# Handing over between row chunks in a leaky-score graph attention: one PSUM bank at a time, score rows turned two steps earlier, row maxima spread differently

## The chip, the cores and the metric

The kernel runs on one core of a Trainium2 chip. The metric is the device time of one execution in microseconds (us), the median of several runs; lower is better. The engines that matter here are PE (TensorE: matmuls and transposes), ACT (ScalarE), DVE (VectorE) and POOL (GpSimd).

## The reference, cut to what matters

Four graph layers follow each other on `x` (2048 nodes, 256 features) with one adjacency matrix `adj` (2048 x 2048); each adds its result to `x`. The change touches the third, a graph attention with leaky scores:

```python
def _L2_gnn_ref(adjacency, features, W, attn):
    h = features @ W
    a1 = attn[:OUT_F, 0]
    a2 = attn[OUT_F:, 0]
    s1 = h @ a1
    s2 = h @ a2
    e = jax.nn.leaky_relu(s1[:, None] + s2[None, :], negative_slope=ALPHA)
    e = jnp.where(adjacency > 0, e, NEG_BIG)
    attention = jax.nn.softmax(e, axis=1)
    h_prime = attention @ h
    return jax.nn.elu(h_prime)
...
h = jnp.maximum(_layernorm(x, axis=-1), 0.0)
x = x + _L2_gnn_ref(adj, h, L2_gnn_W, L2_gnn_attn)
```

The layer before it is a neighbour mean, the one after it an eight-head attention that keeps only the largest score of a row.

## The kernel before, in words

The program is ten stages; `stage_end` makes all engines meet between two stages. The stage of the change (`l2_tensor`, `l2_scalar`, `l2_vector`, `l2_pool`) computes scores transposed: keys on partitions, 512 queries in the free dimension. There are C = 4 chunks of 512 queries and T = 16 key tiles of 128, so NT = 64 steps n, with chunk c = n // 16 and key tile j = n % 16. The program order is written out by hand for every engine, each engine runs its own list in order, and counting semaphores tie them together (`A.sim`, `A.lo`, `A.taken` and so on).

One step n goes through five stations:

- PE `scores(n)`: three matmuls into two of the PSUM banks 4 to 7 (banks 4 and 5 for even n, 6 and 7 for odd n; lines 1082, 1084, 1086). They need the chunk's score rows `shifts` and the banks free again (`A.sim` at n - 1).
- ACT `over(n)` (line 1145) reads one of the two banks, then DVE `joined(n)` (line 1223) adds the other bank and raises `A.sim`.
- ACT takes the exponential twice, once in single precision (line 1155) and once in half precision (line 1160).
- DVE `low(n)` (line 1227) keeps what half precision lost and raises `A.lo`.
- PE `sums(n)`: twelve matmuls (lines 1096 to 1098), three for each of the four query tiles t. Tile t sums in PSUM bank t over the 16 key tiles of the chunk.

PE issues `scores(n + 3)` and then `sums(n)`. ACT issues exp(n), the half-precision exp(n), then `over(n + 2)`.

Three things happen around a change of chunk:

- `shift_columns` on POOL computes 15 small operations (lines 1030 to 1045) for the next chunk, once DVE has found 8 row maxima for it with `nearest_half` (line 1210, one of 24 pieces during the loop, placed by the table `MAX_AT`: the key is the step, the value is the piece; pieces 0 to 7 serve chunk 1, 8 to 15 chunk 2, 16 to 23 chunk 3).
- `rows(c)` on PE turns these columns with four transposes into bank 4 (line 1071), and `rows_kept(c)` on ACT copies them to `shifts` (line 1124).
- `take(c)` on ACT copies the finished sums out of banks 0 to 3 (line 1130). The next chunk's first `sums` may not write them before. Then DVE `rates`, ACT `elu` and DVE `elu_sum`, `elu_kept` finish the chunk's four tiles at steps j around `ELU_AT` = 4, 7, 10, 13 of the next chunk.

Of the kernel before, what the change touches and what calls it, by code (L numbers as in the profile page):

```python
# [8 lines left out]
ACT = mybir.ActivationFunctionType  # L9
# [12 lines left out]
N, D, H = 2048, 256, 8  # L22
DH = D // H
T = N // P
# [3 lines left out]
TC = CH // P  # L28
# [38 lines left out]
def adjacency_net(nc, x, adj, weights, attn, b_nb, b_line, we, be, out, stop):  # L67
    with ExitStack() as ctx:
# [3 lines left out]
        def sem(name):  # L72
            return ctx.enter_context(nc.semaphore(name))
# [56 lines left out]
        psum = ctx.enter_context(nc.psum_tensor("psum", [P, 8, CH], F32))  # L130

        def tp(b, dt=F16):
            return psum[:, 2 * b:2 * b + 2, :].rearrange("p a b -> p (a b)").bitcast(dt)
# [819 lines left out]
        def l1_pool(pool):  # L953
# [15 lines left out]
            for i in range(T):  # L969
# [7 lines left out]
        NT = C * T  # L977
# [6 lines left out]
        sums2 = at(A_XB, [TC, D + 1], F32)  # L984
# [20 lines left out]
        s2_out, span_ok, near_ok = sem("l2_s2_spread"), sem("l2_span"), sem("l2_near")  # L1005
        nearest_ok, pool_step, shift_ok = sem("l2_nearest"), sem("l2_pool_step"), sem("l2_shift_cols")
        rows_ok, shifts_kept = sem("l2_rows_turned"), sem("l2_shifts_kept")
        MAX_AT = {**{j: j for j in range(12)}, **{16 + 2 * i: 12 + i for i in range(8)},
                  **{32 + 2 * i: 20 + i for i in range(4)}}
        TAKE_AT, ELU_AT = 2, (4, 7, 10, 13)  # L1010

        def l2_consts(pool):
            nc.gpsimd.memset(key_cols, 0.0).then_inc(l2c, 1)
# [36 lines left out]
        def l2_tensor(pe):  # L1050
            A = A2
            pe.wait_ge(keys_split, 1)
            for w in range(2):
                for t in range(T):
                    last = pe.transpose(tp(w, BF16)[0:ROWS, P * t:P * t + P], key_cols[:, t, ROWS * w:ROWS * w + ROWS],
                                        ident[:])
                last.then_inc(keys_turned, 1)
            pe.wait_ge(over_kept, 1)
            for c in range(C):
                last = pe.matmul(psum[:, 4 + c, :], ones_b[0:3, :], keys_over[0:3, CH * c:CH * c + CH], start=True, stop=True)  # L1060
            last.then_inc(s2_out, 1)

            def rows(c):
                pe.wait_ge(shift_ok, c + 1)
                if c:
                    pe.wait_ge(A.sim, c * T - 1)
                else:
                    pe.wait_ge(near_ok, 1)
                into = psum[:, 4, :].bitcast(BF16)
                for t in range(TC):  # L1070
                    last = pe.transpose(into[0:ROWS, P * t:P * t + P], shift_cols[:, TC * c + t, :], ident[:])
                last.then_inc(rows_ok, 1)

            def scores(n):
                c, j = n // T, n % T
                if j == 0:
                    pe.wait_ge(shifts_kept, c + 1)
                if n >= 2:
                    pe.wait_ge(A.sim, n - 1)
                over, fifth = psum[:, 4 + 2 * (n % 2), :], psum[:, 5 + 2 * (n % 2), :]  # L1080
                where = no_edge_T[:, j, CH * c:CH * c + CH]
                pe.matmul(over, keys_over[0:ROWS, P * j:P * j + P], shifts[0:ROWS, CH * c:CH * c + CH], start=True,
                          stop=True)
                pe.matmul(fifth, keys_fifth[0:ROWS, P * j:P * j + P], shifts[0:ROWS, CH * c:CH * c + CH], start=True,
                          stop=False)
                pe.matmul(fifth, ident[:], where, start=False, stop=True).then_inc(A.scores, 1)  # L1086

            def sums(n):
                c, j = n // T, n % T
                pe.wait_ge(A.lo, n + 1)  # L1090
                if j == 0 and c:
                    pe.wait_ge(A.taken, c)
                e = probs_hl[n % 4]
                for t in range(TC):
                    o = psum[:, t, 0:D + 1]
                    pe.matmul(o, e[:, 0, P * t:P * t + P], G[:, j, 0, 0:D + 1], start=(j == 0), stop=False)  # L1096
                    pe.matmul(o, e[:, 0, P * t:P * t + P], G[:, j, 1, 0:D + 1], start=False, stop=False)  # L1097
                    last = pe.matmul(o, e[:, 1, P * t:P * t + P], G[:, j, 0, 0:D + 1], start=False, stop=(j == T - 1))  # L1098
                last.then_inc(A.summed, 1)

            rows(0)
            pe.wait_ge(fifth_kept, 1)
            scores(0)
            scores(1)
            scores(2)
            for n in range(NT):
                if n + 3 < NT:
                    if (n + 3) % T == 0:
                        rows((n + 3) // T)
                    scores(n + 3)  # L1110
                sums(n)

        def l2_scalar(act):
            A = A2
            act.wait_ge(keys_turned, 1)
            act.activation(keys_over[0:ROWS, :], tp(0, BF16)[0:ROWS, :], ACT.Copy).then_inc(over_kept, 1)
            act.wait_ge(span_ok, 1)
            act.activation(near, psum[:, 4:8, :].rearrange("p a b -> p (a b)"), ACT.Identity, scale=span[:, 2:3]
                           ).then_inc(near_ok, 1)

            def rows_kept(c):
                act.wait_ge(rows_ok, c + 1)
                bank = psum[:, 4, :].bitcast(BF16)
                act.activation(shifts[0:ROWS, CH * c:CH * c + CH], bank[0:ROWS, 0:CH], ACT.Copy).then_inc(shifts_kept, 1)

            def take(c):
                act.wait_ge(A.summed, c * T + T)
                if c:
                    act.wait_ge(A.ep, c * TC * 2)
                act.activation(sums2, psum[:, 0:TC, 0:D + 1], ACT.Copy).then_inc(A.taken, 1)  # L1130

            def elu(i):
                act.wait_ge(A.ep, 2 * i + 2)
                if i >= 2:
                    act.wait_ge(A.rec, 2 * i - 2)
                b = i % 2
                rate = tiny[:, 4 + b:5 + b]
                act.activation(elu_up[b], sums2[:, i % TC, 0:D], ACT.Relu, scale=rate).then_inc(A.ep_a, 1)
                act.activation(elu_down[b], sums2[:, i % TC, 0:D], ACT.Exp, scale=rate).then_inc(A.ep_a, 1)

            def over(n):
                act.wait_ge(A.scores, n + 1)
                if n >= 3:
                    act.wait_ge(A.hi, n - 2)
                act.activation(logit[n % 3], psum[:, 4 + 2 * (n % 2), :], ACT.Relu).then_inc(A.den, 1)  # L1145

            rows_kept(0)
            over(0)
            over(1)
            for n in range(NT):  # L1150
                c, j = n // T, n % T
                act.wait_ge(A.sim, n + 1)
                if n >= 3:
                    act.wait_ge(A.lo, n - 2)
                act.activation(probs[n % 3], logit[n % 3], ACT.Exp).then_inc(A.num, 1)
                if c and j == TAKE_AT:
                    take(c - 1)
                if n >= 4:
                    act.wait_ge(A.summed, n - 3)
                act.activation(probs_hl[n % 4][:, 0], logit[n % 3], ACT.Exp).then_inc(A.hi, 1)  # L1160
                if n + 2 < NT:
                    if (n + 2) % T == 0:
                        rows_kept((n + 2) // T)
                    over(n + 2)
                if c and j in ELU_AT:
                    elu((c - 1) * TC + ELU_AT.index(j))
            take(C - 1)
            for t in range(TC):
                elu(T - TC + t)
# [6 lines left out]
        def l2_vector(dve):  # L1176
            A = A2
# [47 lines left out]
            def low(n):  # L1225
                dve.wait_ge(A.hi, n + 1)
                dve.tensor_tensor(probs_hl[n % 4][:, 1], probs[n % 3], probs_hl[n % 4][:, 0], ALU.subtract
                                  ).then_inc(A.lo, 1)

            def rates(i):  # L1230
                b = i % 2
                if i % TC == 0:
                    dve.wait_ge(A.taken, i // TC + 1)
                dve.reciprocal(tiny[:, 2 + b:3 + b], sums2[:, i % TC, D:D + 1]).then_inc(A.ep, 1)
                dve.wait_ge(A.ep, 2 * i + 1)
                if i >= 2:
                    dve.wait_ge(A.ep_a, 2 * i - 2)
                dve.tensor_scalar(tiny[:, 4 + b:5 + b], tiny[:, 2 + b:3 + b], kG[:, W2:W2 + 1], None, ALU.mult
                                  ).then_inc(A.ep, 1)
# [12 lines left out]
            for n in range(NT):  # L1252
                c, j = n // T, n % T
                joined(n)
                if n:
                    low(n - 1)
                if n in MAX_AT:
                    nearest_half(2 * TC + MAX_AT[n])
                if c:
                    for t in range(TC):  # L1260
                        i = (c - 1) * TC + t
# [456 lines left out]
```

## Time and profile before

| | before |
|---|---|
| median of 3 runs | 1052.0 us (1049.96 to 1052.96) |
| profiled execution, its own time | 1053.52 us |
| its span (first to last instruction) | 1051.8 us |
| mean granted TensorE clock | 0.925 |
| PE, DVE, ACT busy | 83%, 76%, 66% of the span |
| the 64 steps of the changed stage | first `sums` at 481.9 us, last at 648.6 us of the span |

The span is what the profile shows; the execution's own time holds 1.7 us more around it. The granted clock is the share of TensorE's full speed (2.4 GHz) that it was given; it has two levels, 1.0 and 0.5. A stretch's share of busy time says little about what limits it: that is read from what each engine waits for.

### The profile page before, as it was taken

What the parts mean: (1) busy time and instruction counts of PE and PEld (TensorE: products, weight loads), DVE (VectorE), ACT (ScalarE), POOL (GpSimd) and SP (SyncE); (2) the same over time, 40 slices, a digit from 0 to 9 for tenths busy, and PEclk for the clock granted to TensorE, in tenths of its full rate; (3) what the DMA queues carried; (4) which work ended last, traced back from release to release, by engine and by line L of the source; (5) the groups of instructions that cost most, each with busy time, mean ns of one, the idle gap of its engine ahead of it and who ended that gap; (6) DMA issues with size and microseconds to landing.
All of it is one profiled execution on the core that took longest, in us unless ns stands there. A gap on an engine that the chain in (4) does not pass through costs nothing. (4 is left out here: it accounts for less than half of the span.)

```text
span 1051.8 us, 22317 instructions
## 1 busy us (share of the span) xinstructions
PE 874.0 (83%) x8352; PEld 593.6 (56%) x8352; DVE 798.5 (76%) x1448; ACT 694.2 (66%) x870; POOL 199.9 (19%) x303
## 2 busy tenths in 40 slices
PE   2547999999788977619898996877999999999996
PEld 2435666666545655514454554532677677677665
DVE  3977678888845566678785757558999999999991
ACT  3966667667540101416674767536999999999995
POOL 1015000000046990400220100210111121121121
PEclk9968999999989999757996989886999999999999
DMA  8910000000000000000000000496000000000000
GB/s 338 414 46 1 1 1 1 1 0 1 1 11 1 1 1 1 2 0 1 1 1 1 1 1 1 155 275 140 5 19 10 10 20 10 10 20 10 11 22 12
DMA packets 24927, 40.95 MB, mean 39 GB/s; under 512 B 2080, under 2 KB 21792, under 8 KB 22816
## 3 DMA queue, kind: packets, MB, share of 16 engines
q1 hardware_dynamic: 20272, 35.92, 10.7%
q10 hardware_dynamic: 4592, 4.20, 1.2%
q8 instruction: 39, 0.64, 0.2%
q14 instruction: 24, 0.20, 0.1%
HBM read 31.72 MB, written 8.39 MB: 38 GB/s over the span
## 5 line engine op out<-in xcount | busy, mean ns | idle before, releaser
L1546 ACT ACTIVATE arena<-arena,row_min 128x2048 fp8e4<-128x2048 f32 x128 | 258.0, 2016 | 15.0 <-DVE row_min L1522 15.0
L1462 PE MATMUL psum<-arena 128*128 128x512 f16 x512 | 157.6, 394 | 26.1 <-DVE row_min L1522 15.6
L1522 DVE CUSTOM_DVE_ANT_0 arena<-psum,arena 128x1024 f32<-128x1024 f32 x128 | 156.3, 1224 | 20.4 <-ACT arena L1546 10.3
L1522 DVE CUSTOM_DVE_ANT_0 arena<-psum,arena,row_min 128x1024 f32<-128x1024 f32 x128 | 162.4, 1279 | 0.3 <-PE psum L1462 0.3
L1475 PEld LDWEIGHTS psum<-byte_bit,arena 128*128 128x128 fp8e4 x2048 | 123.9, 98 | 44.4 <-issue 25.1
L1475 PE MATMUL psum<-byte_bit,arena 128*128 128x128 bf16 x2048 | 136.6, 220 | 7.7 <-ACT arena L1554 7.6
L619 PE MATMUL psum<-arena 128*128 128x512 f16 (+1 forms) x384 | 92.9, 379 | 1.0 <-POOLq L146 1.0
L1485 PEld LDWEIGHTS psum<-arena 128*128 128x128 fp8e4 x2048 | 76.3, 98 | 21.5 <-issue 0.9
L380 POOL TENSOR_SCALAR arena<-arena,cols 128x256 f32<-128x256 f32 x56 | 30.8, 571 | 297.8 <-DVE cols L358 297.8
L1554 ACT ACTIVATE arena<-psum 128x512 int32<-128x512 f32 x128 | 77.8, 608 | 13.8 <-PE psum L1475 12.8
L1485 PE MATMUL psum<-arena 128*128 128x64 f16 x2048 | 81.1, 193 | 0.8 <-issue 0.8
L1096 PE MATMUL psum<-arena 128*128 128x257 f16 x256 | 74.9, 293 | 7.9 <-ACT arena L1130 6.6
L434 PE MATMUL psum<-arena 128*128 128x256 f16 (+2 forms) x480 | 76.8, 318 | 0.8 <-DVE arena L362 0.4
L1097 PE MATMUL psum<-arena 128*128 128x257 f16 x256 | 75.6, 295 | 0.0
L1098 PE MATMUL psum<-arena 128*128 128x257 f16 x256 | 75.0, 293 | 0.0
L658 ACT ACTIVATE arena<-arena 128x512 f32<-128x512 f32 x64 | 40.2, 628 | 50.8 <-DVE arena L713 50.8
L593 PE MATMUL psum<-arena 128*128 128x257 f16 x256 | 69.8, 273 | 2.4 <-DVE arena L703 2.4
L594 PE MATMUL psum<-arena 128*128 128x257 f16 x256 | 70.3, 275 | 0.0
L595 PE MATMUL psum<-arena 128*128 128x257 f16 x256 | 69.4, 271 | 0.0
L1462 PEld LDWEIGHTS psum<-arena 128*128 (+1 forms) x512 | 34.6, 98 | 57.2 <-issue 34.9
L877 DVE SCALAR_TENSOR_TENSOR arena<-psum,arena 128x512 bf16<-128x512 f32 x64 | 45.0, 745 | 28.5 <-PE psum L822 28.5
L1145 ACT ACTIVATE arena<-psum 128x512 f32<-128x512 f32 x64 | 37.9, 592 | 41.9 <-PE psum L1086 41.8
(228 smaller groups left out, 1699.8 us busy)
## 6 DMA issues: line engine op xcount, KB each, us to landing
arena<-adj SPq DMA_DIRECT2D x16, 1024.0 KB, 8.5
qk_rows<-arena SPq DMA_DIRECT2D x16, 256.0 KB, 4.3
arena<-qk_rows SPq DMA_DIRECT2D x12, 256.0 KB, 5.6
arena<-qk_rows SPq DMA_DIRECT2D x4, 768.0 KB, 13.1
arena<-x ACTq DMA_DIRECT2D x1, 2048.0 KB, 31.0
x_save<-arena SPq DMA_DIRECT2D x1, 2048.0 KB, 7.3
arena<-qk_rows SPq DMA_DIRECT2D x16, 128.0 KB, 5.2
arena<-x_save SPq DMA_DIRECT2D x16, 128.0 KB, 2.0
```

The costliest lines, as they stand in the source:

```text
L434: last = pe.matmul(dst, lhs(a, k), rhs(b, k), start=(n == 0), stop=(n == len(TERMS) * K - 1))
L594: pe.matmul(o, e[:, 0, P * t:P * t + P], G[:, j, 1, 0:D + 1], start=False, stop=False)
L619: last = pe.matmul(dst, WhnT[:, a, k, P * j:P * j + P], WhnT[:, b, k, bass.ds(c * CH, CH)], start=(m == 1), stop=(m == 3 * K))
L1096: pe.matmul(o, e[:, 0, P * t:P * t + P], G[:, j, 0, 0:D + 1], start=(j == 0), stop=False)
L1097: pe.matmul(o, e[:, 0, P * t:P * t + P], G[:, j, 1, 0:D + 1], start=False, stop=False)
L1098: last = pe.matmul(o, e[:, 1, P * t:P * t + P], G[:, j, 0, 0:D + 1], start=False, stop=(j == T - 1))
L1462: last = pe.matmul(psum[:, 2 * buf + c, :], q4[:, h, bass.ds(n * P, P)], k4[:, h, HB * q + CH * c:HB * q + CH * c + CH], start=True, stop= ...
L1475: last = pe.matmul(psum[:, 6, P * kb:P * kb + P], picks[:, 4 * quad + h, P * j:P * j + P], byte_bit[:, h], start=(h == 0), stop=(h == 3))
L1485: last = pe.matmul(psum[:, 7, 64 * h:64 * h + 64], quad_bytes[h // 4][:, h % 4, P * j:P * j + P], G[:, j, :, DH * h:DH * h + DH], start=(j ...
L1522: dve.tensor_tensor_reduce(ms[h % 4][:, q], psum[:, 2 * buf:2 * buf + 2, :].rearrange("p a b -> p (a b)"), m3[par][:, HB * q:HB * q + HB], ...
L1546: act.activation(picks[:, h].rearrange("p (a b) -> p a b", a=2), ms[h % 4], ACT.Sign, bias=row_min[:, 1, h:h + 1], scale=-1.0, saturate=Fa ...
L1554: act.activation(quads[quad][:, CH * g:CH * g + CH], psum[:, 6, :], ACT.Copy, bias=sum(BYTE_BITS)).then_inc(qd_ok, 1)
```

## The change

- PE: `rows(c)` is issued five steps ahead of the chunk's first step (`ROWS_AHEAD = 5`, so at n = 11, 27, 43, ahead of `sums(n)`) and no longer three. It takes the place of `scores(n + 3)`, which moves behind `sums(n)` in that iteration. The wait for `A.sim` inside it is shifted alike, and the step whose scores next use bank 4 (n = 14, 30, 46) waits until ACT has kept the rows.
- PE: the first `sums` of a chunk waits for each bank by itself, and the last `sums` of a chunk signals each bank when it is done (`bank_done`).
- ACT: `take(c)` is four copies of 257 columns, one a bank, each with its own signal, in place of one copy of 1028. `rows_kept(c)` moves two steps ahead.
- DVE: `MAX_AT` places the 24 pieces at steps 0 to 7; 8, 9, 11, 12, 14, 15, 17, 18; and 20, 22 to 34. Before they were at 0 to 11; 16, 18 to 30; and 32 to 38 by twos. `rates` waits for all four copies.

```diff
-        MAX_AT = {**{j: j for j in range(12)}, **{16 + 2 * i: 12 + i for i in range(8)},
-                  **{32 + 2 * i: 20 + i for i in range(4)}}
+        MAX_AT = {**{i: i for i in range(8)}, **{8 + 3 * i // 2: 8 + i for i in range(8)},
+                  **{20 + 2 * i: 16 + i for i in range(8)}}
         TAKE_AT, ELU_AT = 2, (4, 7, 10, 13)
+        ROWS_AHEAD = 5
+        bank_done = sem("l2_bank_done")
...
             def rows(c):
                 pe.wait_ge(shift_ok, c + 1)
                 if c:
-                    pe.wait_ge(A.sim, c * T - 1)
+                    pe.wait_ge(A.sim, c * T - ROWS_AHEAD + 2)
...
                 if n >= 2:
                     pe.wait_ge(A.sim, n - 1)
+                if (n + ROWS_AHEAD - 3) % T == 0 and n + ROWS_AHEAD - 3 < NT:
+                    pe.wait_ge(shifts_kept, (n + ROWS_AHEAD - 3) // T + 1)
...
             def sums(n):
                 c, j = n // T, n % T
                 pe.wait_ge(A.lo, n + 1)
-                if j == 0 and c:
-                    pe.wait_ge(A.taken, c)
                 e = probs_hl[n % 4]
                 for t in range(TC):
+                    if j == 0 and c:
+                        pe.wait_ge(A.taken, TC * (c - 1) + t + 1)
...
+                    if j == T - 1 and t < TC - 1:
+                        last.then_inc(bank_done, 1)
                 last.then_inc(A.summed, 1)
...
             for n in range(NT):
-                if n + 3 < NT:
-                    if (n + 3) % T == 0:
-                        rows((n + 3) // T)
+                turn_rows = (n + ROWS_AHEAD) % T == 0 and n + ROWS_AHEAD < NT
+                if turn_rows:
+                    rows((n + ROWS_AHEAD) // T)
+                elif n + 3 < NT:
                     scores(n + 3)
                 sums(n)
+                if turn_rows:
+                    scores(n + 3)
...
             def take(c):
-                act.wait_ge(A.summed, c * T + T)
                 if c:
                     act.wait_ge(A.ep, c * TC * 2)
-                act.activation(sums2, psum[:, 0:TC, 0:D + 1], ACT.Copy).then_inc(A.taken, 1)
+                for t in range(TC):
+                    if t < TC - 1:
+                        act.wait_ge(bank_done, c * (TC - 1) + t + 1)
+                    else:
+                        act.wait_ge(A.summed, c * T + T)
+                    act.activation(sums2[:, t], psum[:, t, 0:D + 1], ACT.Copy).then_inc(A.taken, 1)
...
                 if n + 2 < NT:
-                    if (n + 2) % T == 0:
-                        rows_kept((n + 2) // T)
+                    if (n + ROWS_AHEAD - 1) % T == 0 and n + ROWS_AHEAD - 1 < NT:
+                        rows_kept((n + ROWS_AHEAD - 1) // T)
                     over(n + 2)
...
                 if i % TC == 0:
-                    dve.wait_ge(A.taken, i // TC + 1)
+                    dve.wait_ge(A.taken, i + TC)
```

## Rows read from the trace of the kernel before

**Rows 1.** The page: busy time, and the granted clock in 40 slices.
```profile
PE 874.0 (83%) x8352; PEld 593.6 (56%) x8352; DVE 798.5 (76%) x1448; ACT 694.2 (66%) x870; POOL 199.9 (19%) x303
...
PEclk9968999999989999757996989886999999999999
```

**Rows 2.** Windows of the stage: start:end length, busy times, granted clock, DMA.
```profile
507.00:514.00 7.00, 6.17 (x44) 3.40 (x42) 5.00 (x8) 5.01 (x10) 0.00 (x0) 1.00 0.01 2
...
519.00:528.00 9.00, 6.79 (x37) 3.49 (x35) 4.81 (x9) 4.94 (x9) 0.00 (x0) 0.81 0.00 0
528.00:551.00 23.00, 21.75 (x150) 12.90 (x148) 21.41 (x46) 17.69 (x35) 5.36 (x15) 1.00 0.00 1
551.00:570.00 19.00, 15.11 (x70) 7.50 (x71) 12.98 (x23) 11.33 (x21) 0.00 (x0) 0.73 0.01 1
570.00:582.00 12.00, 12.00 (x53) 6.05 (x52) 4.88 (x9) 4.13 (x9) 0.00 (x0) 0.57 0.00 0
...
606.00:624.00 18.00, 15.79 (x87) 8.21 (x85) 8.25 (x14) 10.22 (x19) 0.00 (x0) 0.81 0.00 0
```

**Rows 3.** Groups by line, 482 to 650 us: busy, mean ns, idle before, its releasers.
```profile
L1096 PE MATMUL psum<-arena 128*128 128x257 f16 x256 | 74.9, 293 | 7.9 <-ACT arena L1130 6.6 <-DVE arena L1227 1.2
...
L1082 PE MATMUL psum<-arena 12*128 12x512 bf16 x60 | 25.1, 418 | 6.2 <-ACT arena L1124 3.4 <-DVE arena L1223 2.4
...
L1210 DVE CUSTOM_DVE_ANT_0 arena<-arena 128x1024 f32<-128x1024 f32 x23 | 28.7, 1249 | 0.0
```

**Rows 4.** Timeline, start and length in us: first `sums` matmul of steps 10 to 13.
```profile
505.84 0.27 PE L1096 MATMUL psum<-arena 128*128 128x257 f16 x1
...
508.25 0.27 PE L1096 MATMUL psum<-arena 128*128 128x257 f16 x1
...
510.43 0.27 PE L1096 MATMUL psum<-arena 128*128 128x257 f16 x1
...
513.68 0.27 PE L1096 MATMUL psum<-arena 128*128 128x257 f16 x1
```

**Rows 5.** Timeline, step 16, the first `take`.
```profile
519.47 0.39 PE L1082 MATMUL psum<-arena 12*128 12x512 bf16 x1
...
520.93 0.62 ACT L1155 ACTIVATE arena<-arena 128x512 f32<-128x512 f32 x1
521.45 1.02 ACT L1130 ACTIVATE arena<-psum 128x1028 f32<-128x1028 f32 x1
...
522.61 0.37 PE L1096 MATMUL psum<-arena 128*128 128x257 f16 x1 [2.21 <-ACT arena L1130]
```

**Rows 6.** Timeline, steps 28 and 29, the second `rows`.
```profile
551.27 0.38 PE L1082 MATMUL psum<-arena 12*128 12x512 bf16 x1 [0.75 <-DVE arena L1223]
...
552.03 0.27 PE L1096 MATMUL psum<-arena 128*128 128x257 f16 x1
...
555.25 0.38 PE L1082 MATMUL psum<-arena 12*128 12x512 bf16 x1 [1.40 <-ACT arena L1124]
...
556.01 0.27 PE L1096 MATMUL psum<-arena 128*128 128x257 f16 x1
```

**Rows 7.** Timeline, step 38, a late `joined`.
```profile
587.53 0.38 PE L1082 MATMUL psum<-arena 12*128 12x512 bf16 x1 [0.66 <-DVE arena L1223]
```

**Rows 8.** Timeline, first `sums` matmul of steps 33 and 34.
```profile
573.28 0.42 PE L1096 MATMUL psum<-arena 128*128 128x257 f16 x1
...
577.36 0.42 PE L1096 MATMUL psum<-arena 128*128 128x257 f16 x1
```

**Rows 9.** Timeline, ACT in the stage before: eight copies, then an over(n).
```profile
364.21 3.03 ACT L944 ACTIVATE arena<-psum,arena 128x256 f32<-128x256 f32 x8 [1.43 <-DVE arena L894]
...
526.49 0.60 ACT L1145 ACTIVATE arena<-psum 128x512 f32<-128x512 f32 x1 [3.51 <-PE psum L1086]
```

**Rows 10.** Timeline, POOL: first and last of the 15 operations for chunk 1.
```profile
497.49 0.20 POOL L1030 TENSOR_SCALAR arena<-arena 128x4 f32<-128x4 f32 x1 [60.00 <-DVE arena L1210]
...
505.78 1.13 POOL L1045 TENSOR_TENSOR arena<-arena 128x8 bf16<-128x8 f32 x1
```

**Rows 11.** Timeline, the end of the stage: the first `rates`.
```profile
651.22 0.16 DVE L1234 RECIPROCAL tiny<-arena 128x1 f32<-128x1 f32 x1 [2.66 <-ACT arena L1130]
```

## The prediction, made before the changed kernel ran

> **What bounds the kernel now.** I read the page first. PE is busy 83% of the span, and the row of granted clocks has its lowest slices where the changed stage runs [rows 1]. The stage is about a sixth of the span, so only its loss against its own best step matters. The windows come next: the granted clock is 1.00 in most of the stage and falls at each of the three changes of chunk [rows 2]. The groups by line say what PE waits for: the first `sums` of a chunk waits 6.6 us in all for `take`, the `scores` 3.4 us for `rows_kept` and 2.4 us for `joined` [rows 3]. The timeline gives the price of a step. An undisturbed one lasts 510.43 - 508.25 = 2.18 us, a step in which DVE also finds a maximum 508.25 - 505.84 = 2.41 us [rows 4]. So PE sets the pace, DVE where a maximum falls on every step. At the low clock a step lasts 577.36 - 573.28 = 4.08 us [rows 8].
>
> 64 steps of 2.18 us are 139.5 us; the first to the last `sums` takes 166.7 us. Some 27 us are lost, and the change aims at nearly all the places where they are lost.
>
> **The rows (ROWS_AHEAD).** Before, `scores(16)` stands behind `rows(1)` and ACT's copy of them, and `sums(13)` behind it. The step lasts 513.68 - 510.43 = 3.25 us, 1.07 too many [rows 4]. At the second change it is 556.01 - 552.03 = 3.98 us, 1.80 too many [rows 6]. Of the 3.4 us that `scores` wait for rows in all [rows 3], 1.40 belong to the second change; the third is like the second, about 1.7. Sum 4.6 us. After the change, PE has `sums(11)` (1.33 us, the step less its scores) between the transposes and the first `scores` that needs the copy, and ACT's copy of 0.6 us ends inside it. What stays is four transposes and a switch, which I estimate at 0.4 us. At the second change they fall where PE waits 0.75 us for `joined` anyway [rows 6], so I take 0.1 there: 0.9 us in all. Lower bound 0.3; upper bound as before, 4.6. Gain 3.7 us.
>
> What waits behind: `sums(11)` and `scores(14)` are queued behind `rows(1)`, which waits for POOL's columns. POOL starts at 497.49 and ends at 506.9 [rows 10]; PE would reach `rows(1)` at about 506.9 too (before, `scores(14)` was issued there at 507.49, and one maximum fewer brings it ahead). It is a tie: up to 1 us of waiting is possible. Moving `scores(14)` behind `sums(11)` makes it 1.8 us later; `over`, `joined`, exp and `low` of step 14 shift by that. `low(14)` then still ends about 1 us before `sums(14)` is due, so I cost that at nothing; without the cover it is 1 us a change.
>
> **The take.** ACT reaches it only behind exp(18), that is 521.45 - 519.47 = 1.98 us after `scores(19)` starts, whatever PE does [rows 5]. Then 1.02 us of copy and 0.14 us of signal, and `sums(16)` starts at 522.61 where 520.05 was due: 2.56 us late, 2.21 us of them seen as waiting. With four copies the first bank is free after one. The trace has no 257-column copy. Two rows bound it: 512 columns in 0.60 us [rows 9] against 1028 in 1.02 us is 0.82 ns a column, so 0.39 us for 257; eight copies of 256 columns with a scale take 3.03 us, 0.36 us from start to start [rows 9]. I take 0.39 us for the first, so `sums(16)` starts 0.63 us earlier, 3 x 0.63 = 1.9 us. The others follow at 0.3 to 0.36 us, and PE uses 0.33 us a bank, so they cost PE between nothing and 0.1 us. ACT is busy up to 0.5 us longer a take; the half-precision exp(18) behind it isn't needed for 4 us, so that is hidden.
>
> The Trainium skill bears on this in "ScalarE: Activation LUTs" (What ACT_TABLE_LOAD costs): an ACTIVATE with immediates costs 186 ns besides 0.833 ns a column, neighbours overlapping by 93 ns. That speaks against splitting: four copies would hold ACT 1.3 us, not 1.04, but the first would end after 0.40 us. The rows give the same slope (0.82), so by that page the gain of the first bank would be 0.62 us.
>
> The wait for the bank that PE still fills matters only in the last chunk. There `rates` starts at 651.22, after a copy of 1.02 us [rows 11]; after the change only the fourth copy lies behind the last matmul: 0.6 us, and the next stage starts that much earlier.
>
> **The maxima.** The steps with a maximum next to another cost 0.23 us more each; in 0 to 11 the low clock hides the first ones, and of the last five, two or three go: 0.4 us. At step 38 a `joined` that came late behind a maximum and the tail of an elu cost 0.7 us [rows 7]; that maximum moves to 34. The pairs at 14, 15 and 17, 18 cost DVE 1.25 us each [rows 3], 2 maxima in 3 steps being 2.0 us a step against PE's 2.18. Gain 1.1 us; bounds -1 and 2. In steps 19 to 31 as many maxima lie as before, and DVE remains nearly full (21.41 of 23 us busy [rows 2]); that stays.
>
> **The clock.** Length times (1 - clock) is the time lost at the low level: 1.7 us in 519 to 528, 5.1 in 551 to 570, 5.2 in 570 to 582, 3.4 in 606 to 624 [rows 2], together 15.4 us. It fell once behind the second `rows` (after waits of 0.75 and 1.40 us close together [rows 6]) and three times around a `take` (2.21 us); it did not fall at the first `rows` (clock 1.00 in 507 to 514 [rows 2]). The drop of the second `rows` should go: 5.1 us. A `take` of 1.6 us of waiting lies between 1.40, which took the clock down only with company, and 2.21, which did each time. I give it about one in two, and the mean price of the four stretches, 3.85 us: 3 x 0.55 x 3.85 = 6.4 us against 10.3. Gain 5.1 + 3.9 = 9.0 us; bounds 0 and 15.4.
>
> **Sum.** 3.7 + 1.9 + 0.6 + 1.1 + 9.0 = 16.3 us off the profiled execution's 1053.5: 1037.2. That execution was 1.5 us above the median of the runs, probably with more low clock than they had, so less is to be regained against the median. I say 1038.
>
> **Rivals.**
> - *Every wait still drops the clock.* The waits get shorter, not away, and the drops stay, also around the second `rows`. For it: all three takes dropped it. Against it: the first `rows`, whose step was 1.07 us too long [rows 4], didn't. Only 7.3 us are gained: 1046.
> - *No drop at all.* For it: most steps between the changes ran at 1.00 with short waits in them. Against it: 1.6 us is nearer to the 2.21 that always dropped it than those are. 7.3 + 15.4 gives 1031.
> - *The hand-over only moves.* ACT's in-order list holds `take` back anyway, the columns come 1 us late at `rows`, and the moved `scores` costs 1 us a change. Gain 7.3 - 3 - 1 = 3 us or less with the clock as before: 1050. This is also the case that the change doesn't do what it says.
> - *Slower: DVE carries PE into the low clock.* The place is steps 17 to 31, where DVE is nearly full. The pairs of maxima moved to 14 to 18 make it enter that stretch 2 to 3 us late; PE then waits briefly in each step. If the clock falls and stays low for it, a step costs 1.9 us more [rows 8]; 15 steps are 28 us, against 16 gained: about 1065. It turns the sign from nine such steps on. Against it: DVE was as full in 528 to 551 and the clock stayed at 1.00 [rows 2]; and a low clock gives DVE time to catch up.
>
> The Trainium skill, "TensorE: Matmul & The Clock Gate" (HAM oscillation), describes a kernel where the wait at the start of every tile sent the clock down anew each time. [...]
>
> **How the numbers follow.** Likeliest, 1034 to 1042: 0.50. All drops stay, 1046: 0.21. No drop, 1031: 0.16. Only moved, 1050: 0.08. Slower: 0.05. The range holds the first three cases with a us around the outer two: 1030 to 1047. A measurement of this kernel tells 0.3%, some 3 us, from no change. Faster by more 0.88, within 0.07, slower 0.05.
>
> **What would show it.** In the new profile: four copies of about 0.39 us at line 1130's place; the wait before the first `sums` of a chunk near 1.6 us instead of 2.21; almost none for `rows_kept`; `rows` at steps 11, 27, 43 with at most 0.5 us before them; first to last `sums` near 151 us instead of 166.7; clock 1.00 around step 29. Wrong would be: copies over 0.5 us, `sums(14)` waiting for `low(14)`, PE waiting for POOL, or the low clock in as many windows as before. A shift of the clock's falls in the stages behind would move the total by some us without any of these.

## The result and the profile after

| | before | after |
|---|---|---|
| median (of 4 runs each) | 1052.5 us | 1039.4 us (1036.6 to 1042.8) |
| ratio of the two | | 0.990, 95% interval 0.985 to 0.995 |
| profiled execution, its own time | 1053.5 us | 1040.8 us |
| span | 1051.8 us | 1039.0 us |
| first to last `sums` of the stage | 166.7 us | 152.3 us |

A second set of five runs of the same kernel gave 1037.9 us, ratio 0.987 (0.984 to 0.989). The forecast was 1038.

The step at which a take falls, and the first `rows`, in the changed kernel's timeline (start, length; line numbers are now 1073 for the transposes, 1086 to 1090 for `scores`, 1100 for the first `sums` matmul, 1133 for the copy of the rows, 1143 for the take). These answer to [rows 4] and [rows 5]:

```profile
508.14 0.39 PE L1073 MATMUL psum<-ident,arena 128*12 128x128 bf16 x4
508.46 0.28 PE L1100 MATMUL psum<-arena 128*128 128x257 f16 x1
508.56 0.59 ACT L1133 ACTIVATE arena<-psum 12x512 bf16<-12x512 bf16 x1
...
509.90 0.39 PE L1086 MATMUL psum<-arena 12*128 12x512 bf16 x1
...
511.51 0.27 PE L1100 MATMUL psum<-arena 128*128 128x257 f16 x1
```
```profile
521.06 0.62 ACT L1168 ACTIVATE arena<-arena 128x512 f32<-128x512 f32 x1
...
521.59 1.19 ACT L1143 ACTIVATE arena<-psum 128x257 f32<-128x257 f32 x4
522.11 0.27 PE L1100 MATMUL psum<-arena 128*128 128x257 f16 x1 [1.90 <-ACT arena L1143]
```

The transposes come at 508.14, ACT copies them at 508.56 while PE works on `sums(11)`, and `scores(14)` starts at 509.90 with nothing to wait for. I call step n the time from the start of `sums(n - 1)` to that of `sums(n)`. The two steps around the transposes last 1.74 and 3.05 us, 0.43 more than two plain ones. `sums(16)` starts 0.52 us after the take begins, before it was 1.16 us; all four copies take 1.19 us.

POOL's last operation for chunk 1, beside the last one before [rows 10]:

```profile
506.92 0.22 POOL L1047 TENSOR_TENSOR arena<-arena 128x8 bf16<-128x8 f32 x1
```

It ends 1 us ahead of the transposes. The groups by line over the stage answer to [rows 3]:

```profile
L1100 PE MATMUL psum<-arena 128*128 128x257 f16 x256 | 72.3, 282 | 8.4 <-ACT arena L1143 5.7 <-issue 1.4 <-DVE arena L1240 1.2
...
L1143 ACT ACTIVATE arena<-psum 128x257 f32<-128x257 f32 x16 | 4.9, 386 | 1.8 <-PE psum L1102 1.8
```

By this row PE still waits 5.7 us for the take in all, before it was 6.6. The row says too much: in this trace the record of the last score matmul ahead of each take (line 1090) is missing, as 16 of the 64 of that line are, so the idle time is counted from the matmul before it. The kernel "loop begun later" below has the same step of 3.92 us with all its records:

```profile
525.07 0.37 PE L1088 MATMUL psum<-arena 12*128 12x512 bf16 x1
525.38 0.39 PE L1090 MATMUL psum<-arena,ident 128*128 128x512 bf16 x1
...
527.34 0.27 PE L1100 MATMUL psum<-arena 128*128 128x257 f16 x1 [1.57 <-ACT arena L1146]
```

So a take costs 1.57 us of waiting (1.63 at the second), and no longer 2.21: 4.8 us in all. The windows (length, busy PE, PEld, DVE, ACT, POOL, granted clock, DMA) answer to [rows 2]:

```profile
516.00:528.00 12.00, 10.05 (x73) 6.30 (x72) 10.84 (x21) 9.04 (x20) 4.18 (x12) 1.00 0.00 0
528.00:551.00 23.00, 21.27 (x148) 12.95 (x150) 21.34 (x46) 18.19 (x37) 1.04 (x4) 1.00 0.00 1
...
562.00:575.00 13.00, 13.00 (x49) 5.88 (x48) 4.95 (x10) 5.69 (x11) 3.55 (x13) 0.50 0.00 1
575.00:600.00 25.00, 24.43 (x169) 14.51 (x171) 19.23 (x43) 20.10 (x40) 0.00 (x0) 1.00 0.00 1
600.00:637.00 37.00, 33.70 (x240) 21.21 (x243) 26.31 (x55) 29.77 (x61) 0.00 (x0) 1.00 0.00 1
```

One low stretch is left in the loop, behind the second take; before there were four. And at the end, the counterpart of [rows 11]:

```profile
635.85 1.32 ACT L1143 ACTIVATE arena<-psum 128x257 f32<-128x257 f32 x4 [1.77 <-PE psum L1102]
637.20 0.16 DVE L1247 RECIPROCAL tiny<-arena 128x1 f32<-128x1 f32 x1 [2.01 <-ACT arena L1143]
```

From the start of the last `sums` (635.25) to the first `rates` is 1.95 us; before it was 2.60.

I split the loop by its 63 steps. Where the clock was low, a step is compared with the same step at full clock in another execution; the rest is what the engines cost each other. The loop's first step, in which the low clock of its beginning ends, is counted to the rest; it lasted 0.3 us longer after than before.

| first to last `sums` | before | after | gain |
|---|---|---|---|
| all | 166.7 | 152.3 | 14.4 |
| of it, steps lengthened by the low clock | 14.2 | 6.3 | 7.9 |
| the rest | 152.5 | 146.0 | 6.5 |

With the 0.65 us at the end the stage is 15.05 us shorter. The span is 12.8 us shorter: the loop began 1.0 us later in this execution and the stages behind it took 1.2 us more.

### The profile page after: what moved, and what is told of

Read it like the earlier page. It is cut to its first block and busy times, and to the rows that moved or that the text cites. A ratio compares the mean times of both kernels' runs of the same rounds, so it can differ in the third digit from the quotient of the medians.

```text
span 1039.0 us, 22306 instructions
## 1 busy us (share of the span) xinstructions
PE 860.0 (83%) x8326; PEld 590.1 (57%) x8352; DVE 797.6 (77%) x1448; ACT 694.3 (67%) x882; POOL 198.2 (19%) x303
## 5 line engine op out<-in xcount | busy, mean ns | idle before, releaser
L1567 ACT ACTIVATE arena<-psum 128x512 int32<-128x512 f32 x128 | 77.6, 607 | 15.2 <-PE psum L1488 14.4
L1100 PE MATMUL psum<-arena 128*128 128x257 f16 x256 | 72.3, 282 | 8.4 <-ACT arena L1143 5.7
L1101 PE MATMUL psum<-arena 128*128 128x257 f16 x256 | 72.9, 285 | 0.0
L1102 PE MATMUL psum<-arena 128*128 128x257 f16 x256 | 72.1, 282 | 0.0
L593 PE MATMUL psum<-arena 128*128 128x257 f16 x256 | 69.8, 273 | 2.4 <-DVE arena L703 2.4
L594 PE MATMUL psum<-arena 128*128 128x257 f16 x256 | 70.3, 275 | 0.0
L595 PE MATMUL psum<-arena 128*128 128x257 f16 x256 | 69.4, 271 | 0.0
L710 DVE SCALAR_TENSOR_TENSOR arena<-arena,psum 128x512 f32<-128x512 f32 x64 | 44.0, 688 | 26.1 <-issue 14.9
```

Source lines behind the costliest of these rows:

```text
L1567: act.activation(quads[quad][:, CH * g:CH * g + CH], psum[:, 6, :], ACT.Copy, bias=sum(BYTE_BITS)).then_inc(qd_ok, 1)
```

## The experiments

The runs of one kernel spread by 2 to 22 us, so each was timed in five rounds beside the kernel before on the same chip; not all kernels were timed on the same chip, and medians of two of them are compared with that reserve. The profile is of one execution each. "Loop" is first to last `sums` in the profiled execution, "low" the low stretches inside it after its first steps.

| kernel | median us | ratio (95%) | loop us | low us |
|---|---|---|---|---|
| changed, second set | 1037.9 | 0.987 (0.984 to 0.989) | 152.3 | 13.7 |
| rows alone | 1047.6 | 0.998 (0.995 to 1.001) | 152.3 | 6.8 |
| take by banks alone | 1048.0 | 0.995 (0.992 to 0.997) | 160.6 | 13.7, 3.4, 6.8 |
| maxima alone | 1047.9 | 0.999 (0.996 to 1.001) | 159.1 | 10.2, 3.4, 3.4 |
| changed without the maxima | 1041.3 | 0.992 (0.989 to 0.995) | 152.0 | 10.2 |
| changed + filler | 1032.3 | 0.983 (0.980 to 0.985) | 146.6 | none |
| before + filler | 1040.7 | 0.993 (0.989 to 0.997) | 155.7 | 6.8 |
| before + `TAKE_AT` 1 | 1037.9 | 0.988 (0.985 to 0.991) | 151.3 | 10.2 |
| changed + `TAKE_AT` 1, one copy | 1031.0 | 0.983 (0.978 to 0.988) | 142.6 | none |
| changed + `TAKE_AT` 1 | 1027.7 | 0.978 (0.975 to 0.982) | 141.1 | none |
| the same, maxima on light steps | 1027.4 | 0.977 (0.975 to 0.979) | 139.6 | none |
| changed, loop begun later | 1038.1 | 0.993 (0.989 to 0.996) | 149.5 | none after the start |

### One part at a time

**Rows alone.** The kernel before with the diff's edits of `rows`, `scores`, `rows_kept` and the loop over n:

```diff
+        ROWS_AHEAD = 5
-                    pe.wait_ge(A.sim, c * T - 1)
+                    pe.wait_ge(A.sim, c * T - ROWS_AHEAD + 2)
```

Expected:

> The kernel before with the earlier rows alone (the three rows turned five steps ahead and their copy with them; one copy of 1028 columns, old placing of the maxima). Theory A (the gain is made of short waits removed plus low-clock stretches that these waits had caused): the three row waits cost 0.4 us a change and no longer 1.1, 1.8 and 1.7, a static gain of about 3.5 us, plus the low-clock stretch at the second change, 5.1 us: 1044 us against about 1052.5, and the granted clock falls only behind the takes. Rival B (only the takes bring the clock down, the stretch at the second rows was an accident of one execution): 3.5 us, 1049. Rival C (the waits only move): 1052.

Measured: 1047.6. The steps do what theory A says: the two steps around the rows take 0.43 us more than plain ones at the third change (1.74 and 3.05 us; at the first 2.25 and 3.05, since a maximum still lies there), nothing beyond the wait for `joined` at the second, and the steps around the rows are 3.5 us shorter in all. In the profile the clock fell behind the first take only, 6.8 us; but that execution, 1040.7 us, was the fastest of the twelve. Over the runs less came out of it than 8 us; the median lies near rival B, and the ratio's interval reaches from no gain to 5 us. The static part is confirmed, a regular gain of 5.1 us of clock at the second rows is not.

**Take by banks alone.**

```diff
-                act.activation(sums2, psum[:, 0:TC, 0:D + 1], ACT.Copy).then_inc(A.taken, 1)
+                for t in range(TC):
...
+                    act.activation(sums2[:, t], psum[:, t, 0:D + 1], ACT.Copy).then_inc(A.taken, 1)
```

> The kernel before with the bank-by-bank take alone. Theory A: each first sums of a chunk 0.64 us earlier and 0.6 us at the end of the stage, 2.5 us static; about half of the drops of the clock around a take go, 3 to 4 us more: about 1046.5, with the low clock at the second rows still there in most executions. Rival B (1.6 us of waiting is still enough to bring the clock down each time): 1050. Rival C (the shorter take never drops the clock, and these drops were two thirds of the 15.4 us): 1040.

Measured: 1048.0, between theory A and rival B. The steps with a take last 3.92 us and no longer 4.56, with 1.57 us of waiting and no longer 2.21. All three takes brought the clock down all the same, as rival B has it: windows behind the first one,

```profile
515.00:523.00 8.00, 6.43 (x45) 3.65 (x43) 6.92 (x11) 6.35 (x15) 0.00 (x0) 1.00 0.00 0
523.00:538.00 15.00, 15.00 (x62) 7.09 (x60) 7.51 (x13) 6.62 (x14) 0.00 (x0) 0.54 0.00 1
538.00:566.00 28.00, 25.99 (x181) 15.27 (x179) 26.48 (x57) 22.01 (x43) 4.99 (x15) 1.00 0.00 1
```

The third line speaks on [rows 6]. This kernel still has the second `rows` at its old place, with much the same waits:

```profile
554.84 0.39 PE L1083 MATMUL psum<-arena 12*128 12x512 bf16 x1 [0.60 <-DVE arena L1230]
558.81 0.38 PE L1083 MATMUL psum<-arena 12*128 12x512 bf16 x1 [1.41 <-ACT arena L1127]
```

0.60 and 1.41 us, and the clock stayed at 1.00 in 538 to 566. In the kernel before, 0.75 and 1.40 us had gone ahead of a fall. The maxima alone and the two kernels further down that keep the old rows have 0.74 to 0.75 and 1.40 to 1.41 us there, and the clock stayed high in all three.

**Maxima alone.** Only `MAX_AT` as in the diff.

> The kernel before with the new placing of the 24 maxima alone. Theory A: 0.7 us in steps 7 to 11 and 0.7 us at step 38 are gained and 0.1 us at step 15 lost, 1.3 us static, no change in the number of drops: 1051. Rival B (fuller steps 12 to 18 make joined late and PE waits there): 1053 to 1054. Rival C (the second change is relieved since steps 32 to 38 have fewer maxima, so a drop goes): 1046.

Measured: 1047.9, ratio 0.999 (0.996 to 1.001): no change that can be told. Steps 7 to 13 are shorter by 0.2 us where a maximum went, step 38 lasts 2.18 and no longer 2.91, no step grew. Rival B is out. Again the second `rows` kept its step of 3.97 us and the clock stayed high there, while all three takes dropped it.

**The changed kernel with the old maxima.** The same table put back.

> The changed kernel with the maxima at their old places. Theory A (the new places are worth 0.7 us in steps 7 to 13 and 0.7 at step 38 and nothing for the clock): 1039 to 1040 against the changed kernel's 1038 to 1039. Rival B (they are what calms the second change; without them the clock falls longer): 1042 or more.

Measured: 1041.3, against 1039.4 and 1037.9 with the new table: 1.9 to 3.4 us, a little over theory A's number and below rival B's. The three medians come from different chips and the intervals of the ratios touch or overlap, so this is not clear of noise; in the steps at full clock the old table costs 1.6 us. The clock fell once, behind the first take.

### Is it the waiting that costs the clock?

**Filler.** PE is kept busy while it waits for the take, with matmuls that nobody reads (the bank is free by then, `A.sim` says so):

```diff
+                if n and n % T == 0:
+                    pe.wait_ge(A.sim, n + 3)
+                    for _ in range(FILL):
+                        pe.matmul(psum[:, 4, :], ident[:], no_edge_T[:, 0, 0:CH], start=True, stop=True)
                 sums(n)
```

> The changed kernel with seven matmuls of 512 columns (about 1.5 us, their result is read by nobody) put on PE between scores(n + 3) and the first sums of chunks 1, 2 and 3, where it waits for the take. Theory A (part of what a take costs is the low clock that the waiting causes): the step with the take keeps its 3.92 us or grows by up to 0.2, the clock stays high behind all three, and the low stretches there (3 to 6 us a run on average) go: about 1034. Rival B (waiting at a take doesn't cause the low clock): the falls stay and the time is 1039 to 1041.

Measured: 1032.3, 5.6 us less than the changed kernel on the same chip. The filler starts late at the first take, since it waits for `joined(18)`, so that step even lasts 4.42 us:

```profile
519.75 1.69 PE L1122 MATMUL psum<-arena,ident 128*128 128x512 bf16 x7 [0.87 <-DVE arena L1241]
521.50 0.27 PE L1103 MATMUL psum<-arena 128*128 128x257 f16 x1
```

The clock is 1.00 over the whole loop:

```profile
484.00:632.00 148.00, 139.46 (x956) 83.84 (x969) 123.53 (x244) 116.31 (x231) 16.41 (x45) 1.00 0.00 1
```

1.69 us of useless work in a wait makes the kernel faster than leaving the wait empty. The steps agree: the fillers lengthen two of them by 0.7 us, and 6.3 us of low clock are gone. Theory A fits. One profile alone would not show it, since the filler also moves the steps behind it by 0.5 us, and the kernel begun later (below) lost its fall without any filler. The next kernel is the stronger case.

**Filler in the kernel before** (nine matmuls):

> The kernel before with nine matmuls of 512 columns (1.9 us, read by nobody) between scores(n + 3) and the first sums of chunks 1, 2 and 3. Theory A (the low clock behind the takes comes from the waiting, not from the take as such): the steps with a take stay at 4.6 us or grow by up to 0.4, the low stretches behind them go, also the chance that a stall at the rows is added to them: 1052 less 7 to 10 us: about 1043.5. Rival B (the row waits of up to 1.4 us bring the clock down instead once the takes don't): 1048.

Measured: 1040.7; nine of the twelve runs lie at 1039 to 1043 us, three at 1049, and the profile is of one of the nine. The takes keep their 4.56 us, with the same copy as in the kernel before, and none of them brings the clock down; in the profiles of the three kernels that have the old rows and leave this wait empty (before, take alone, maxima alone) all nine did. So it is the waiting, not the take, that costs the clock. One fall is left in the profile, in steps 46 and 47, behind the third `rows`:

```profile
590.00:606.00 16.00, 14.44 (x74) 7.40 (x74) 8.73 (x15) 9.85 (x19) 0.00 (x0) 0.79 0.01 2
```

So a row wait of 1.4 us can bring it down too. Over the kernels with the old rows (before, take alone, maxima alone, before with filler, before with `TAKE_AT` 1), 3 of the 10 second and third row waits did, and none of the 5 first ones, which are shorter.

**The same loop, begun later.** ACT writes the copy ahead of the loop twice, the first time behind a semaphore of its own:

```diff
+            act.activation(near, psum[:, 4:8, :].rearrange("p a b -> p (a b)"), ACT.Identity, scale=span[:, 2:3]
+                           ).then_inc(once, 1)
+            act.wait_ge(once, 1)
```

> The changed kernel with one copy of ACT ahead of the 64 steps done twice (the same values written again, about 1.9 us), so that the whole loop runs some 1.8 us later and is otherwise the same. Theory A (whether a take's wait of 1.9 us brings the clock down depends on when it falls, not on its length alone): the falls lie at other takes than the second, or there are more or fewer of them, and the time differs from 1038 + 1.8 by 2 us or more either way. Rival B (the second take falls for a reason of its own, such as step 32's fuller engines): the clock falls again at the second take alone, for about 13.6 us, and the time is 1040.

Measured: 1038.1. The steps with a take last 3.92, 4.06 and 3.92 us, as in the changed kernel, and this time none of the three brought the clock down:

```profile
566.00:572.00 6.00, 6.00 (x44) 3.63 (x42) 4.02 (x9) 4.27 (x9) 4.22 (x15) 1.00 0.00 0
572.00:575.00 3.00, 3.00 (x22) 1.77 (x21) 1.66 (x3) 2.45 (x7) 0.00 (x0) 1.00 0.02 5
```

Instead the low clock at the loop's beginning lasted to 496 and not to 486 us, which cost back 3.8 us in the first three steps. Of theory A the profile bears out that the falls move. The time is 1.7 us off 1039.8 where it asked for 2, since the clock lost at the start takes back more than half of the 6.3 us regained behind the second take. Rival B does not fit this execution.

**The changed kernel once more:**

> The changed kernel once more, with more runs. Executions of one kernel differ by up to 13 us here. Theory A (they differ only in where and how long the clock is low; the steps at full clock are the same to 0.1 us): 1037 to 1041, and the steps without a low clock last what they did in the first profile, 3.92 us at a take and 1.74 and 3.05 us at the rows. Rival B (the first four runs were lucky): 1043 or more.

Measured: 1037.9 (1034.4 to 1038.8). All steps outside the low clock agree with the first profile to 0.06 us, and the fall is again behind the second take:

```profile
560.00:575.00 15.00, 14.84 (x60) 7.13 (x60) 6.77 (x14) 6.75 (x14) 3.66 (x15) 0.54 0.00 1
```

### Is it the copy or ACT's order that keeps the take late?

**`TAKE_AT` = 1 on the changed kernel.** The prediction had taken as given that the take starts 1.98 us after `scores(19)`.

```diff
-        TAKE_AT, ELU_AT = 2, (4, 7, 10, 13)
+        TAKE_AT, ELU_AT = 1, (4, 7, 10, 13)
```

> The changed kernel with ACT reaching the take one step earlier (TAKE_AT = 1: behind exp(17), before the half-precision exp(17)). Theory A (what keeps sums(16) waiting 1.76 us is not the copy but ACT's list, which puts the copies behind exp(18) and so behind scores(19)): the first bank is copied while PE still does the last sums, the wait of 1.6 us before sums(16) goes almost wholly, no drop of the clock is left around a take: 3 x 1.7 us static and 3 to 6 us of clock less than the changed kernel's 1039.4, so about 1031. Rival B (the half-precision exp(17) and low(17) become late, and PE waits for them at sums(17) instead): 1037 to 1040. Rival C (the time is given back in the next stages, where the clock falls elsewhere): 1036.

Measured: 1027.7, 10 to 12 us less than the changed kernel. The copies now stand behind exp(17) (line 1168) in ACT's list:

```profile
518.01 0.62 ACT L1168 ACTIVATE arena<-arena 128x512 f32<-128x512 f32 x1
...
518.53 1.20 ACT L1143 ACTIVATE arena<-psum 128x257 f32<-128x257 f32 x4
518.69 0.38 PE L1086 MATMUL psum<-arena 12*128 12x512 bf16 x1
519.45 0.27 PE L1100 MATMUL psum<-arena 128*128 128x257 f16 x1
```

The copies start while PE does the last matmuls of the old chunk, and `sums(16)` starts 2.19 us after `sums(15)`, a plain step. The second take costs 0.3 us, the third nothing. No fall of the clock is left in the loop. Theory A, and more than it said (1031). Low and high halves of exp(17) are not missed.

**`TAKE_AT` = 1 on the kernel before**, one copy:

> The kernel before with TAKE_AT = 1 alone, one copy of 1028 columns behind exp(17). Theory A (ACT's order holds the take back): the copy can start when sums(15) ends, about 1.35 us after scores(18)'s successor begins, so the first sums of a chunk start 1.0 to 1.2 us late and no longer 2.4: 3.6 to 4 us static and fewer falls of the clock, about 1044, more than the bank-by-bank copy alone gave (1048). Rival B (without banks the copy waits for the whole of the last sums and hands nothing back): 1050 or more.

Measured: 1037.9, as much as the whole change. The copy waits for `sums(15)` and no longer for ACT's list:

```profile
520.65 1.03 ACT L1130 ACTIVATE arena<-psum 128x1028 f32<-128x1028 f32 x1 [0.21 <-PE psum L1098]
521.57 0.62 ACT L1160 ACTIVATE arena<-arena 128x512 f16<-128x512 f32 x1
521.82 0.27 PE L1096 MATMUL psum<-arena 128*128 128x257 f16 x1 [0.35 <-ACT arena L1130]
```

A step with a take lasts 2.70 us, 0.5 too many, against 2.4 in the kernel before. Theory A's mechanism, but I had expected 1044: the wait that is left is a quarter of the old one, not half.

**One copy in the changed kernel with `TAKE_AT` = 1:**

> Earlier rows, new placing of the maxima, TAKE_AT = 1, but the take as one copy of 1028 columns: against the changed kernel with TAKE_AT = 1 (1027.7) only the banks are missing. Theory A (at this place the banks are worth what the one copy keeps waiting, 2.70 against 2.18 us at a step with a take): 3 x 0.5 us and 0.6 at the end of the stage: about 1029.7. Rival B (the wait of about 0.5 us also brings the clock down in some executions): 1032.

Measured: 1031.0, 3.3 us more than 1027.7, which was measured on another chip. The steps give the banks 2.3 us at this place (2.70 against 2.19, 3.17 against 2.52 and 2.70 against 2.18 us a step, and 0.6 at the end). No fall of the clock in the profile.

**Maxima on light steps**, with `TAKE_AT` = 1:

```diff
-                  **{20 + 2 * i: 16 + i for i in range(8)}}
+                  **{n: 16 + i for i, n in enumerate((20, 23, 26, 29, 32, 33, 35, 36))}}
```

> The changed kernel with TAKE_AT = 1 and with maxima 16 to 23 on steps in which DVE has no row statistics and rates to do (20, 23, 26, 29, 32, 33, 35, 36; before 20, 22 to 34). Theory A (the stalls of 0.7 us at step 22, 0.2 at 26 and about 0.8 at 27 and 28 come from a maximum next to elu_kept and rates): these go, 1.7 us less than with TAKE_AT = 1 alone: 1026. Rival B (DVE is full in this stretch wherever the maxima lie): 1027.6, the stalls only move.

Measured: 1027.4. The stalls at steps 22, 26, 28 and 34 went (2.91 to 2.18, 2.35 to 2.18, 3.45 to 3.05, 2.36 to 2.18) and the loop is 1.5 us shorter, as theory A says. The total isn't, by more than 0.2 us. From the last `sums` matmul of line 1100 to the end the profile shows 1.1 us more than without the edit (402.8 against 401.7 us); in both executions the clock rose for good at 707 us, though one had reached the last stage earlier. Where the rest went is open.

## Why the prediction was right, point by point

- **The rows.** Forecast 3.7 us, with 0.4 us left at the first and third change and 0.1 at the second. In the changed kernel 0.43 us are left at the first and third; 0.64, 1.79 and 1.31 us are gained at the three, 3.7 in all (3.5 with the rows alone). The working held, and at the second change the transposes did fall into the wait for `joined` (7.36 us for steps 27 to 29, before 9.15: 1.79 gained of the 1.80 that were too many).
- **POOL.** I called it a tie at 506.9 us. PE came to the transposes only at 508.14, since they stand behind all of `sums(10)`, so there was 1 us to spare.
- **The take.** The copies took 0.386 us each in the mean (forecast 0.39), `sums` came 0.64 us earlier at the first and third take (0.63) and 0.51 at the second, 0.65 us at the end (0.6), PE not held up by banks 2 to 4. The four took 1.19 us, 0.27 us apart, less than the 0.30 to 0.36 I had bounded. The waiting before `sums` was 1.57 to 1.63 us (forecast 1.6); the 1.90 of the changed kernel's row comes of the missing record. The half-precision exp behind it was indeed not missed. One reading was wrong and did no harm: with steps of 4.56 against 2.18 us, `sums(16)` had been 2.38 us late, not 2.56.
- **The maxima.** Forecast 1.1 us; in the steps of the kernel with them alone 1.1 us against the take alone and 1.4 against the kernel before. Pairs next to each other cost nothing there; together with the earlier rows, step 15 lasts 2.31 us, 0.13 too many.
- **The clock.** Forecast 9.0 us, measured 7.9 us in the profiled execution. The sum came out in part by luck; two terms inside it do not stand as they were reasoned. *The drop of the second `rows` should go: 5.1 us.* It did go, but it was no property of that place: waits of 0.60 to 0.75 and 1.40 us left the clock high in the four other kernels with the old rows, and in two of those the third `rows` brought it down. *3 x 0.55 x 3.85 us at the takes:* one of three fell and not 1.65, but for 13.7 us, which is 6.3 us in the steps; forecast 6.4. That the two errors cancel is luck. The reason was wrong too, as far as one profile a kernel tells: the shorter wait of 1.57 us alone still brought the clock down at all three takes, while the old wait of 2.21 us with the earlier rows did so at one.
- **The whole.** Static (the steps without what the low clock adds) 7.3 us forecast, 6.5 + 0.65 = 7.15 measured. All together 15.05 us in the stage against 16.3; the median moved by 13.1 us (14.2 in the second set), forecast 14.
- **The rivals.** *Every wait still drops the clock* held for the takes of the take alone, 3 of 3, and not for the changed kernel, 1 of 3 in each of its two profiles. *Slower by DVE* did not show: step 15 grew by 0.13 us. *The hand-over only moves* holds for none of the parts.
- **What it did not see.** The largest cost at the change of chunk was not the size of the copy but its place in ACT's list. I had written it down, 1.98 us after `scores(19)` "whatever PE does", and treated it as fixed. One number moved by one step is worth as much as the whole change, and on top of it 10 to 12 us more.

The prediction set the figures of the Trainium skill ("ScalarE: Activation LUTs", What ACT_TABLE_LOAD costs) against splitting: by an estimate from them four copies take 1.3 us and one 0.40. The trace has 1.19 and 0.386 us.

## What to carry to other kernels

When an engine waits for a copy, look first at what stands ahead of the copy in the copying engine's own list, and only then at how long the copy is. Price a wait on TensorE twice: once as the time it lasts, once as the low clock it can bring, here as much again (in the kernel before 4.6 us at the rows and 7.1 at the takes, against 14.2 by the clock); matmuls that nobody reads are a quick way to measure the second part, and splitting a kernel's steps into low-clock and full-clock ones makes effects of 0.5 us visible in runs that differ by 10. Don't tie a fall of the clock to its place from one execution. And when a wait doesn't fit the steps around it, count the matmuls ahead of it: a record can be missing from a trace.

## What the runs showed of the hardware that was not expected

- Falls of the granted clock depend on when a wait lies, not only on how long it is. Take waits of 1.57 to 1.63 us (steps of 3.92 to 4.06 us) went with a fall at 1 of 3 places in each of three profiles (the changed kernel twice, and with the old maxima), at 3 of 3 with the take alone, and at none when the loop began later. Longer ones, of 2.21 to 2.27 us, went with a fall at 3 of 3 places before and with the maxima alone, and at 1 of 3 with the rows alone. Sorted by the rows instead, the takes brought the clock down in 9 of 9 cases with the old rows and in 4 of 15 with the earlier ones, whatever their length; each kernel has one profile (the changed one two), and that of the rows alone was its fastest run. When the loop began later, the low clock at its start lasted 10 us longer instead. What decides it stays open.
- A low stretch in the loop lasted 3.4, 6.8, 10.2 or 13.7 us, with PE busy all the time in most of them.
- During a low stretch DVE catches up: with the take alone, step 22, 2.91 us in every other kernel without lighter maxima, lasted 2.18 us after the clock had been low in steps 17 to 20.
